# Two residual GNN layers on one core: three layer 0 products behind group 0's columns, a quarter of the mask chunks converted by GpSimd

## What was changed

The products of layer 0 of group 4 move from behind chunks 9 and 10 of group 0 to behind group 0's columns, ahead of those of groups 5 and 6; turns, sum of maxima and bias fold stand one chunk later. Group 5 takes the banks `acc0` and group 6 the banks `work`. GpSimd converts every chunk n with n % 4 == 2 (but not chunk 2), 31 of 128, and counts them on a semaphore of its own. SyncE's queue, no longer GpSimd's, issues the loads of x of groups 5 to 7, each behind the last chunk of its group. ScalarE does its copy of the turned x1 (`x1_high`) of groups 2 to 4 one to two chunks earlier (group 4's: behind chunk 13 rather than 15).

```diff
@@ -32,14 +32,14 @@
 GD = TPG * D
 
 
-TURN_BEHIND = {1: [2, 3], 2: [4], 3: [5], 4: [6], 5: [7], 8: [8, 9]}
-PRODUCT_BEHIND = {1: [2], 2: [3], 3: [4], 4: [5], 5: [6], 6: [7], 9: [8], 10: [9]}
-FOLD_AT, MAXIMA_AT, BIAS_AT = 7, 9, 11
-
-LATER = {0: (5, 6), 1: (7,)}
+TURN_BEHIND = {1: [2, 3], 2: [4], 3: [5], 4: [6], 5: [7], 8: [8], 9: [9]}
+PRODUCT_BEHIND = {1: [2], 2: [3], 3: [4], 4: [5], 5: [6], 6: [7]}
+FOLD_AT, MAXIMA_AT, BIAS_AT = 7, 10, 12
+
+LATER = {0: (4, 5, 6), 1: (7,)}
 AHEAD = 6
 
-SPLIT_BEHIND = {0: (9, 12, 14), 1: (10, 13, 15), 2: (12, 15, 15), 3: (13, 15, 15), 4: (15, 15, 15), 5: (15, 15, 15),
+SPLIT_BEHIND = {0: (9, 12, 14), 1: (10, 13, 15), 2: (11, 14, 15), 3: (12, 15, 15), 4: (13, 15, 15), 5: (15, 15, 15),
                 6: (15, 15, 15)}
 
 FINAL_ORDER = [GROUPS - 1, 0] + list(range(GROUPS - 2, 0, -1))
@@ -139,7 +139,7 @@
         work = [bank("work0"), bank("work1")]
         acc0 = [bank("acc0_0"), bank("acc0_1")]
         L4, L5, T, Sb = bank("L4"), bank("L5"), bank("T"), bank("S")
-        L0_BANK = {g: acc0 if g == 6 else [L4, L5] for g in range(GROUPS)}
+        L0_BANK = {g: {5: acc0, 6: work}.get(g, [L4, L5]) for g in range(GROUPS)}
         L1_BANK = [L4, T, L5, L4]
         TP_BANK = [T, L5]
         END_BANKS = {GROUPS - 1: work, 0: acc0, 6: [L4, L5], 5: [T, Sb], 4: work, 3: acc0, 2: [L4, L5]}
@@ -167,6 +167,15 @@
         def uses(n):
             return [m for m in range(n + 1) if slot_of(m) == slot_of(n)]
 
+        def by_pool(n):
+
+            return n % 4 == 2 and n > 2
+
+        def converted(engine, n):
+
+            count = len([m for m in range(n + 1) if by_pool(m) == by_pool(n)])
+            engine.wait_ge(S["pool_mask_ready" if by_pool(n) else "mask_ready"], count)
+
         block = ctx.enter_context(nc.Block())
 
         @block.sync
@@ -181,8 +190,16 @@
             for n in range(1, GROUPS * CHUNKS):
                 if len(uses(n)) > 1:
 
-                    sp.wait_ge(S["mask_ready"], uses(n)[-2] + 1)
+                    converted(sp, uses(n)[-2])
                 load(n, slot_of(n))
+                g = n // CHUNKS
+                if n % CHUNKS == CHUNKS - 1 and g >= EARLY:
+
+                    if g == 5:
+                        sp.wait_ge(S["row0_ready"], 4)
+                    else:
+                        sp.wait_ge(S["row_ready"], g - 2)
+                    sp.dma_start(x_in[g], xtile[g]).then_inc(x_got[g], 16)
             for n, g in enumerate(FINAL_ORDER[:-1]):
                 for h in range(2):
                     sp.wait_ge(S["act_out"], TPG * n + 2 * h + 2)
@@ -210,18 +227,40 @@
             for g in range(EARLY, GROUPS):
                 pool.dma_start(x_turned[g], xT[g]).then_inc(xT_got[g], 16)
 
-            pool.wait_ge(S["row0_ready"], 4)
-            pool.dma_start(x_in[5], xtile[5]).then_inc(x_got[5], 16)
-            pool.wait_ge(S["row_ready"], 4)
-            pool.dma_start(x_in[6], xtile[6]).then_inc(x_got[6], 16)
-            pool.wait_ge(S["row_ready"], 5)
-            pool.dma_start(x_in[7], xtile[7]).then_inc(x_got[7], 16)
-
-            pool.wait_ge(S["l1_taken"], TPG)
-            nc.gpsimd.tensor_copy(own_end[0], own[0]).then_inc(S["own_moved"], 1)
-            pool.wait_ge(S["row0_ready"], 6)
-            pool.wait_ge(S["tp_ready"], 4)
-            nc.gpsimd.tensor_copy(x1_end[1], x1[1]).then_inc(S["own_moved"], 1)
+            def convert(g, c):
+                n = g * CHUNKS + c
+                pool.wait_ge(adj_in[slot_of(n)], 16 * len(uses(n)))
+                o = (g * JT + c * CT) * IW
+                nc.gpsimd.tensor_copy(mask8[:, o:o + CT * IW], stage[slot_of(n)], saturate=False
+                                      ).then_inc(S["pool_mask_ready"], 1)
+
+            def move_homes():
+
+                pool.wait_ge(S["l1_taken"], TPG)
+                pool.wait_ge(S["row_ready"], 5)
+                nc.gpsimd.tensor_copy(own_end[0], own[0]).then_inc(S["own_moved"], 1)
+                pool.wait_ge(S["row0_ready"], 6)
+                pool.wait_ge(S["tp_ready"], 4)
+                nc.gpsimd.tensor_copy(x1_end[1], x1[1]).then_inc(S["own_moved"], 1)
+                pool.wait_ge(S["own_moved"], 2)
+
+            for g in range(GROUPS):
+                if g == EARLY - 1:
+
+                    pool.wait_ge(S["l0_ready"], 2 * GROUPS)
+                if g == GROUPS - 3:
+
+                    converted(pool, g * CHUNKS - 1)
+                    pool.wait_ge(S["x1_ready"], TPG)
+                if g == GROUPS - 2:
+                    pool.wait_ge(S["x1_ready"], TPG * EARLY)
+                if g == GROUPS - 1:
+                    pool.wait_ge(S["biasb_ready"], 1)
+                    pool.wait_ge(S["wparts_ready"], 4)
+                    move_homes()
+                for c in range(CHUNKS):
+                    if by_pool(g * CHUNKS + c):
+                        convert(g, c)
 
         @block.scalar
         def _(act):
@@ -249,6 +288,8 @@
 
                     act.wait_ge(S["l0_ready"], 2 * GROUPS)
                 if g == GROUPS - 3:
+
+                    converted(act, g * CHUNKS - 2)
                     act.wait_ge(S["x1_ready"], TPG)
                 if g == GROUPS - 2:
                     act.wait_ge(S["x1_ready"], TPG * EARLY)
@@ -258,7 +299,8 @@
                 for c in range(CHUNKS):
                     if g == GROUPS - 1 and c == CHUNKS // 2:
                         act.wait_ge(S["own_moved"], 2)
-                    convert(g, c)
+                    if not by_pool(g * CHUNKS + c):
+                        convert(g, c)
                     if g >= 1:
                         split, first, last = SPLIT_BEHIND[g - 1]
                         if c == split:
@@ -476,13 +518,11 @@
             for c, w in enumerate((wself, wnb)):
                 nc.vector.tensor_scalar(side(w_hi, c), plain(w), wscale[:, c:c + 1], None, ALU.mult
                                         ).then_inc(S["wparts_ready"], 1)
-            take_l0(4, 0)
             dve.wait_ge(S["wparts_ready"], 2)
             for c, w in enumerate((wself, wnb)):
                 nc.vector.scalar_tensor_tensor(out=side(w_lo, c), in0=plain(w), scalar=wscale[:, c:c + 1],
                                                in1=side(w_hi, c), op0=ALU.mult, op1=ALU.subtract
                                                ).then_inc(S["wparts_ready"], 1)
-            take_l0(4, 1)
             dve.wait_ge(S["wprod_ready"], 4)
             dve.wait_ge(S["bcomb_in"], 16)
             nc.vector.tensor_tensor(biasb[:, :], acc0[1][:, 0:D], biasb[:, :], ALU.add).then_inc(S["bias_steps"], 1)
@@ -598,9 +638,12 @@
                     pe.wait_ge(S["xT_taken"], n + 1)
                 elif half == 0:
                     pe.wait_ge(xT_got[g], 16)
-                if g == 6:
+                if g == 5:
 
                     pe.wait_ge(S["biasb_ready"], 1)
+                elif g == 6:
+
+                    pe.wait_ge(S["xT_taken"], 2 * EARLY)
                 elif g == 7:
                     pe.wait_ge(S["l1_taken"], TPG)
                 elif n >= 2:
@@ -652,7 +695,7 @@
                     pe.wait_ge(S["comb_taken"], g)
                 for j in range(first, end):
                     if j % CT == 0:
-                        pe.wait_ge(S["mask_ready"], g * CHUNKS + j // CT + 1)
+                        converted(pe, g * CHUNKS + j // CT)
                     q = j % 4 * SREP
                     last = mm(Sb[q:q + SREP, :], xs[:, j * SREP:(j + 1) * SREP],
                               mask8[:, (g * JT + j) * IW:(g * JT + j + 1) * IW],
@@ -690,7 +733,7 @@
                     j = g * TPG + k
                     if j == 0:
 
-                        pe.wait_ge(S["l0_taken"], 2 * 6 + 2)
+                        pe.wait_ge(S["l0_taken"], 2 * 5 + 2)
                     y_of(j)
                     last = aggregate_row(acc0, 0, j, j == 0, j == JT - 1)
                     if k == TPG - 1:
@@ -755,7 +798,8 @@
                     layer0_products(2 * n)
                     layer0_products(2 * n + 1)
                 if g == 1:
-                    pe.wait_ge(S["xT_taken"], 2 * EARLY)
+
+                    pe.wait_ge(S["l0_taken"], 2 * 6 + 2)
                 elif g >= 2:
 
                     pe.wait_ge(S["own_ready"], TPG * (g - 1))
```

More of the change, by code:

```diff
@@ L152, in build @@
             turned xT_taken l0_ready l0_taken wprod_ready wprod_taken wmax_ready wsum_ready wscale_steps
-            wscale_ready wparts_ready bcs_ready bias_steps biasb_ready mask_ready s_ready srow_ready comb_ready
+            wscale_ready wparts_ready bcs_ready bias_steps biasb_ready mask_ready pool_mask_ready s_ready srow_ready comb_ready
             comb_taken scol_ready dmax_ready rdeg_ready nb_scale_ready pre_ready u_ready st_ready mv_ready
```

## What the kernel has to compute

```python
# layer 0
s    = adj @ x[:, 0]                      # 0 where a row has no neighbour
h    = relu(x @ w_self.T + s[:, None] * w_neigh.sum(1)[None, :])
x1   = layernorm(x + h)
# layer 1
deg  = (adj > 0).sum(1)
agg  = (adj > 0) @ x1 / max(deg, 1)
comb = concat([x1 @ W_self + b_self, agg @ W_nb + b_nb]) @ W_comb + b_comb
out  = layernorm(x1 + relu(comb))
```

## Baseline

| | before |
|---|---|
| median of 3 runs | 372.04 us (369.56, 372.04, 372.07) |
| the profiled execution's own time | 371.67 us |
| its span in the trace | 369.9 us |
| PE busy | 348.7 us (94%), 2822 matmuls |
| DVE busy | 202.2 us (55%) |
| ACT busy | 165.5 us (45%), of it 128 conversions of mean 1.05 us |
| POOL busy | 12.5 us (3%) |
| granted TensorE clock, mean of the span | 0.988 |

### Its profile

The page is one execution under the profiler, slowest core; times in us unless marked ns, Lnnn a source line. Parts: engine busy times, 40 slices in busy tenths (PEclk is TensorE's granted clock), DMA queues, the critical chain, the costliest instruction groups (busy, mean ns, idle before and its releaser), DMA issues.

```text
span 369.9 us, 6939 instructions
## 1 busy us (share of the span) xinstructions
PE 348.7 (94%) x2822; PEld 275.0 (74%) x2822; DVE 202.2 (55%) x732; ACT 165.5 (45%) x205; POOL 12.5 (3%) x24
## 2 busy tenths in 40 slices
PE   2999888899999999989999999999999999999993
PEld 1766665586766867876887688768896888888882
DVE  3335776774755835705822580158004999660875
ACT  2335875959878746575365666110011223310200
POOL 8000000000000000000000110000000000000000
PEclk9999989899999999999999999999999999999999
DMA  8999997999998948984997496000000021201010
GB/s 272 408 400 409 410 408 286 364 413 353 393 408 309 365 144 267 371 299 169 341 282 294 151 367 223 2 2 2 2 0 2 16 100 58 113 2 58 23 64 28
DMA packets 23455, 79.31 MB, mean 214 GB/s; under 512 B 2704, under 2 KB 3360, under 8 KB 23424
## 3 DMA queue, kind: packets, MB, share of 16 engines
q1 hardware_dynamic: 21456, 72.16, 52.5%
q0 software_dynamic: 1968, 6.71, 4.9%
HBM read 74.67 MB, written 4.19 MB: 213 GB/s over the span
## 4 chain that ended last, share of the span: by engine, by line
PE 81%; DVE 7%; DMA 7%; ACT 4%; issue 1%; SPq 0%; DVEq 0%
PE work L675 34%; PE acc L675 9%; PE L L611 8%; PE L L726 7%; PE L L675 6%; DMA arena<-adjT_dram 5%; ACT mask L232 3%; PE T L726 2%; PE S L675 2%; PE T L675 2%; DVE mask L424 2%; PE S L668 2%; DMA w<-w0T_dram 2%; PE S L657 2%; DVE srow L314 1%; PE T L711 1%
## 5 line engine op out<-in xcount | busy, mean ns | idle before, releaser
L675 PE MATMUL work<-yhl,mask 128*128 128x256 f16 x1312 | 147.0, 273 | 0.0
L675 PEld LDWEIGHTS work<-yhl,mask 128*128 128x128 fp8e4 x1312 | 128.4, 98 | 16.4
L232 ACT ACTIVATE mask<-arena 128x1024 fp8e4<-128x1024 int32 x95 | 97.8, 1053 | 47.0 <-DMA arena<-adjT_dram 47.0
L675 PE MATMUL acc<-yhl,mask 128*128 128x256 f16 x384 | 46.2, 279 | 1.0 <-DVE yhl L309 1.0
L675 PEld LDWEIGHTS acc<-yhl,mask 128*128 128x128 fp8e4 x384 | 37.9, 101 | 8.7 <-issue 2.5
L403 DVE TENSOR_TENSOR x1T_lo<-T,x1T_hi 128x512 f16<-128x512 f32 x8 | 5.5, 691 | 66.0 <-ACT x1T_hi L238 66.0
L232 ACT ACTIVATE mask<-mask 128x1024 fp8e4<-128x1024 int32 x33 | 33.9, 1054 | 8.9 <-DMA mask<-adjT_dram 8.9
L276 ACT ACTIVATE mask<-mask,shift,rstd 128x256 f32<-128x256 f32 x20 | 10.4, 589 | 39.0 <-DVE shift L561 39.0
L238 ACT CAST x1T_hi<-T 128x512 f16<-128x512 f32 x8 | 4.7, 583 | 49.8 <-PE T L711 49.8
L611 PE MATMUL L<-w,x0T 128*128 128x256 f32 x80 | 21.5, 418 | 3.5 <-DVE x0T L303 2.3
L410 DVE SCALAR_TENSOR_TENSOR yhl<-L,yhl 128x256 f16<-128x256 f32 x24 | 10.2, 424 | 24.4 <-ACT yhl L244 24.4
(11 more groups left out here) (136 smaller groups left out, 360.8 us busy)
## 6 DMA issues: line engine op xcount, KB each, us to landing
arena<-adjT_dram SPq DMA_DIRECT2D x95, 512.0 KB, 6.3
mask<-adjT_dram SPq DMA_DIRECT2D x33, 512.0 KB, 7.8
mask<-xtile_dram POOLq DMA_DIRECT2D x7, 512.0 KB, 9.0
out_dram<-mask SPq DMA_DIRECT2D x10, 256.0 KB, 2.0
mask<-xT_dram POOLq DMA_DIRECT2D x3, 512.0 KB, 22.3
mask<-xtile_dram SPq DMA_DIRECT2D x1, 512.0 KB, 4.3
mask<-wc_dram POOLq DMA_DIRECT2D x1, 512.0 KB, 14.8
out_dram<-spare SPq DMA_DIRECT2D x2, 256.0 KB, 2.0
```

The lines of the kernel that those rows point to most:

```text
L232: nc.scalar.activation(mask8[:, o:o + CT * IW], stage[slot_of(n)], ACT.Sign, saturate=False).then_inc(S["mask_ready"], 1)
L675: last = mm(dst, mask8[:, o:o + P], yhl[:, (2 * j + part) * D:(2 * j + part + 1) * D], start=(clear and part == 0), stop=(stop and part == ...
```

## Forecast, written ahead of the run

TensorE, busy for 94% of the span, was taken to bound the kernel. 1.03 + 1.19 us won against 1.5 + 1.2 lost gave +0.5 us; with clock and ScalarE's lead, 371.8 us was taken, range 367.5 to 377 us.

## On the chip

The kernel now needs 0.92% more time.

| | before | after |
|---|---|---|
| median of 20 runs | 371.23 us (368.75 to 374.06) | 374.58 us (371.67 to 378.44) |
| ratio | | 1.0092, 95% interval 1.007 to 1.0114 |
| a second set, 17 and 6 runs | 371.29 us | 375.29 us, ratio 1.0119, interval 1.0083 to 1.0156 |
| span of the profiled execution | 369.9 us | 370.7 us |
| own time less span | 1.8 us | 2.36 us (median of its runs) |

The kernel became slower by 0.9%, some 3.4 us. The profiled execution is one of the quick ones of its kind: the median span of the 20 runs is 372.2 us. Own time is the measured time of an execution, of which the traced span is a part. Ratios leave out slow executions, as one of 416.04 us at a granted clock of 0.847 among the 12 of the kernel with GpSimd's part alone. From the page of the kernel after: busy time of each engine, then the granted clock in tenths and the bytes moved in the 40 slices.

The account below looks back on a forecast made before the run.

Parts of the forecast that it names:

- the term for these copies: Behind stage 0's products, two groups' copies, 1.28 us each, stand ahead of group 1's columns: about 1.2 us lost.
- the low clock: Behind TensorE's waits (16 products took 5.39 us at 49.40): may move either way, by up to 1.8 us.
- The last step of the sum: From +0.5 us for the summed terms to the forecast of 371.8 us, with the clock and ScalarE's lead considered.
- ScalarE's lead: ScalarE running ahead was said to help a little; no size of its own was given.
- The wait of 1.03 us ahead of group 4's products: TensorE's wait there goes, as these products no longer follow their copy at once: 1.03 us won.
- the wait of 1.19 us: At 166.52 us TensorE waits for x1's low part; with ScalarE's copy behind chunk 13 this goes: 1.19 us won.
- Group 0's columns: They start near 45 us instead of 48.49, 3.4 us earlier, after VectorE's weights' split, bias and copy of the sums.
- the 0.5 us lost: Stage 0: columns 3.4 us earlier but 3.95 us of products behind them; about 0.5 us lost beside the 1.03.
- 16 products behind the columns: Group 4's products, moved behind group 0's columns, were taken to need 3.95 us there.
- The rival named for slower: GpSimd holds VectorE: 0.4 us in each of eight stages, low clock 1.8 us more: 377 us; over 1% slower 0.17.

Follow-up runs that it names:

- GpSimd's part alone: The changed kernel with the layer 0 products back in their old places; GpSimd's conversions, SyncE's x loads and ScalarE's earlier copies kept: 372.19 us, ratio 1.0009.

## Review

### Why the prediction was wrong

The forecast was 371.8 us against 372.04, no change to speak of. Measured in 20 runs each: 374.58 against 371.23 us, slower by 0.92% (0.7 to 1.14%). That lies inside the stated range of 367.5 to 377 us, but a time a touch shorter was forecast and a clearly longer one came.

**The main cause** is the order of VectorE's work in stage 1. With groups 5 and 6 both copied out of PSUM behind stage 0, four copies stand ahead of the copy of group 1's sums. TensorE waits 1.29 us ahead of group 1's columns (eight small matmuls that take in that copy), where it did not wait before, and everything of VectorE in that stage comes later. With only the two copies for group 6 moved behind the copy of the sums, the kernel took 371.38 us beside 375.29 us for the changed kernel on the same chip, ratios of 1.0008 and 1.0119 to the old kernel: 3.9 us for 1.2 us of copies (3.1 us by the ratio of the 20 runs).

**The step that failed** is the term for these copies. The prediction said "about 1.2 us more" and set the low clock aside: it "may move either way". The wait was right (1.29 us). Its price was not. From the first layer 1 product of group 0 to the columns of group 2 the two traces of the changed kernel take 35.90 and 37.53 us, the one with the two copies moved 33.13 us. In the first, about 1.2 of the 2.8 us are the wait, and 1.7 us low clock right behind it: 24 products took 4.19 instead of 2.78 us and the next 16 took 3.92 instead of 3.62. In the second, 1.2 of the 4.4 us are the wait; the products behind it ran at the upper level. Some 10 us later TensorE waited 0.65 and 1.28 us for VectorE ahead of the turns (transposes) of group 1's x1 (0.47 us with the copies moved), 1.5 us more, and then the clock fell, for another 1.7 us. So the term was a wait, a chance of low clock and what a later VectorE does to the rest of the stage, and it should have carried all three.

From 68 to 110 us all six traces with that wait show a low clock: a mean of 0.89 or 0.79 from 68 to 84 us, or of 0.93 from 84 to 110 us. Time lost is the length times what is missing: 0.11 x 16 = 1.8 us, 0.21 x 16 = 3.4 us, or 0.07 x 26 = 1.8 us. In four of the six it begins at the columns of group 1 or the products behind them, in two only behind the later waits. Of the four traces without the wait, the old kernel's lost 1.8 us and the three others none, although one of these had the later waits too (0.62 and 1.27 us, with GpSimd's conversions and no layer 0 move). Why the clock falls behind one wait and not behind another as long is not settled; without the extra wait TensorE still waits 0.7 to 1.0 us a little earlier.

**The last step of the sum** failed too. Its terms came to +0.5 us, which is 372.5 us; 0.7 us was then taken off for ScalarE's lead and a clock that "may move either way". No row gives that size, and it turned the sign against the 372.04 us of before.

**Steps that held.** The wait of 1.03 us ahead of group 4's products went. ScalarE's earlier copy took the wait of 1.19 us out of stage 4: from the columns of group 2 to those of group 6 it is 114.91 us instead of 116.28 us, 1.37 us won. Group 0's columns came 3.0 us earlier against the last products before them (13.87 instead of 16.84 us) where the text had 3.4, with 2.63 us of waiting for VectorE's weights, bias and sums where it had some 1.5 us. With the layer 0 move alone, stage 0 as a whole took 29.45 instead of 29.34 us, less than the 0.5 us lost that was forecast; 16 products behind the columns took 3.62 us at the upper clock where the text had 3.95.

**Costs not foreseen.** Group 7's chunks end later (the last conversion starts at 236.40 instead of 229.89 us), since GpSimd's first one there stands behind its two copies of finished blocks. ScalarE's copy of group 6's turned x1 stands behind the last chunk, and TensorE waited 0.75 us for it in one trace of the changed kernel, not at all in the other, and 1.9 us with GpSimd's conversions and no layer 0 move. With that copy behind chunk 13 instead, the wait was gone and the kernel took 1.0064 of the old one. And the part of the measured time that lies outside the traced span grew from 1.8 to 2.36 us.

**The rival named for slower**, GpSimd disturbing VectorE, is real in the trace; its share of the time was not separated. VectorE is busy 4.7 us longer for the same instructions. A conversion took 1.04 us, and an operation of VectorE that met one took 0.98 instead of 0.16 us (timeline of both engines in the changed kernel; the rows between them and those of other engines are left out):

```profile
54.23 0.16 DVE L390 TENSOR_SCALAR r<-r 128x4 f32<-128x4 f32 x1
54.27 1.04 POOL L234 CAST mask<-mask 128x1024 fp8e4<-128x1024 int32 x1 [3.85 <-DMA mask<-adjT_dram]
54.34 0.98 DVE L392 TENSOR_TENSOR rt<-rt,sd 128x4 f32<-128x4 f32 x1
...
55.36 0.16 DVE L395 SCALAR_TENSOR_TENSOR r<-rt,r 128x4 f32<-128x4 f32 x1
```

The Trainium skill, "SBUF — State Buffer", section "Who interferes with whom", says that a VectorE instruction with two SBUF inputs contends with a GpSimd instruction that reads SBUF, and that one in a 2-port mode contends with GpSimd too; of the latter it says "Whoever issues first gets the shared pair for the whole instruction". The trace agrees: the held operation has two SBUF inputs, started 0.07 us behind the conversion and ended with it. It costs time where TensorE waits for VectorE. In stage 1 VectorE's way from the copy of the degrees to the first of x1 took 8.48 and 8.43 us in the changed kernel and 6.91 us where GpSimd converted nothing in groups 0 to 2; that kernel took 1.0052 (1.0023 to 1.0081) of the old one, against 1.0092 (1.007 to 1.0114). In the trace with the two copies moved this way took 6.90 us with all conversions in place, so part of the 3.9 us may be that VectorE met them at other points. With GpSimd's conversions and no layer 0 move the kernel took 1.0009 (0.9978 to 1.004) of the old one; with the move, the copy of the bias ahead of group 0's columns could be held as well, as it was in three of the five traces that have the move and conversions in group 0. In one of them, with group 7 taken from GpSimd, that copy took 1.12 instead of 0.29 us, and TensorE waited 3.08 us there (DVE, then POOL):

```profile
45.40 1.12 DVE L530 TENSOR_SCALAR biasb<-biasb 128x256 f32<-128x256 f32 x1
```

```profile
45.33 1.04 POOL L234 CAST mask<-mask 128x1024 fp8e4<-128x1024 int32 x1 [4.08 <-DMA mask<-adjT_dram]
```

**Open.** The layer 0 move alone, with the same four copies and the same wait of 1.29 us, measured 1.0026 (0.9995 to 1.0057), some 1 us, and the GpSimd part alone 1.0009: 0.35% in sum, while joined they cost 0.92 to 1.19%. So the order of the copies seems to cost more where GpSimd converts as well. A VectorE that starts stage 1 later and is then held is one reading of this, and the held bias (0.4 to 0.8 us) is a thing that only the joined kernel has; the rest of the gap is within the spread of the intervals, or lies in how often the clock falls, and was not taken apart. The move of three loads of x to SyncE's queue and ScalarE's earlier copies were not tried by themselves; both were kept where the loss was gone.

### What to carry to other kernels

Work that fills one engine's wait has an outlet on another: when products move, follow the copies that take them out of PSUM, and put those behind whatever the bounding engine waits for next. Price a new wait of TensorE at its length plus the low clock that the trace shows behind such waits, and look what the later engine meets next: taking away a wait of 1.3 us gave back 3.9 us here, while the same wait without GpSimd's conversions stood in a kernel only some 1 us slower. When a helper engine takes a share of conversions, check what its first chunk of each group stands behind in its own order, and whether the helped engine's urgent copy stands behind the last chunk.

### What the hardware showed that was not expected

- An operation of VectorE on 128x4 numbers that starts while GpSimd converts can be held until the conversion ends: in four traces such operations took 0.25 to 1.02 instead of 0.16 us, by how much of the conversion was left. The other way round, a conversion that started while VectorE worked took up to 2.57 instead of 1.04 us.
- Own time less span depends on how much GpSimd converts: 1.8 us with no conversion and with 16 or 20, 1.94 us with 27, 2.34 to 2.38 us with 31. No trace shows what this is.
- One kernel's granted clock differs from execution to execution: the 16 products behind group 0's columns took 3.70 us in one trace of the changed kernel and 5.93 us in another, with the same wait of 2.63 us ahead of them.
